# Two input buffers and later gate products in the middle stage, earlier loads of attention rows in the last stage

## The edit

In the middle stage the three inputs get a second buffer: attention output and x in the space that the attention stage's own inputs held, the gate in a new tile. The load of chunk 1 is issued at the start of the stage, that of chunk c + 2 after the store of chunk c's x1. TensorE projects chunks 0 and 1 first; the gate products are cut off `rest` and come behind the projection of chunk c + 2. In the last stage the attention rows have semaphores of their own, and their next load is issued when their buffer's transposes are done, no longer behind the store.

```diff
+        spent = flat[:, 0:sum(sizes[0:2])].bitcast(F32)
+        self.o_in = [x.rearrange("p (m t) -> p m t", t=CH) for x in (o_in, spent[:, 0:MQ * CH])]
+        self.x_in = [x.rearrange("p (t d) -> p t d", d=D) for x in (x_in, spent[:, MQ * CH:])]
+        self.g_in = [g_in.rearrange("p (t d) -> p t d", d=D), None]
...
+        weights.g_in[1] = sb("g_in1", [P, TT, D])[:]
...
+            load(sp, 1)
             store_x1(0)
-            load(sp, 1)
+            load(sp, 2)
             for c in range(NCH - 2):
                 store_x1(c + 1)
-                load(sp, c + 2)
+                if c + 3 < NCH:
+                    load(sp, c + 3)
                 store_rest(c)
...
-                pe.wait_ge(loaded, 48 * (c + 1))
+                pe.wait_ge(loaded[c % 2], 48 * (c // 2 + 1))
...
                 last.then_inc(wT_done, 1)
+
+            def gates(c):
                 pe.wait_ge(wT_ready, c + 2)
...
             project(0)
+            project(1)
             for c in range(NCH - 1):
-                project(c + 1)
                 rest(c)
+                if c + 2 < NCH:
+                    project(c + 2)
+                gates(c)
             rest(NCH - 1)
+            gates(NCH - 1)
...
             for i in range(NCH // 2 - 1):
                 for u in range(2):
+                    sp.wait_ge(t_done, KO * (2 * i + u + 1))
+                    inputs.load_heads(sp, 2 * i + 2 + u, u)
+                for u in range(2):
                     store(2 * i + u, u)
                     inputs.load(sp, 2 * i + 2 + u, u)
-                    inputs.load_heads(sp, 2 * i + 2 + u, u)
...
             def turn(i, u):
-                pe.wait_ge(loaded[u], 48 * (i + 1))
+                pe.wait_ge(inputs.heads_loaded[u], 16 * (i + 1))
...
-                    dve.wait_ge(loaded[u], 48 * (i + 1))
+                    dve.wait_ge(loaded[u], 32 * (i + 1))
```

More of the change, by code:

```diff
@@ L1443, in __init__ @@
         self.dram = dram
-        self.o_in = o_in.rearrange("p (m t) -> p m t", t=CH)
-        self.g_in = g_in.rearrange("p (t d) -> p t d", d=D)
-        self.x_in = x_in.rearrange("p (t d) -> p t d", d=D)
+        spent = flat[:, 0:sum(sizes[0:2])].bitcast(F32)
+        self.o_in = [x.rearrange("p (m t) -> p m t", t=CH) for x in (o_in, spent[:, 0:MQ * CH])]
+        self.x_in = [x.rearrange("p (t d) -> p t d", d=D) for x in (x_in, spent[:, MQ * CH:])]
+        self.g_in = [g_in.rearrange("p (t d) -> p t d", d=D), None]
         self.oT = sb("oT", [P, MQ, D])
@@ L1454, in __init__ @@
         self.w_loaded = sem("e_w_loaded")
-        self.loaded = sem("e_loaded")
+        self.loaded = [sem(f"e_loaded{i}") for i in range(2)]
         self.tables = sem("e_tables")
@@ L1471, in tokens @@
             return self.dram[name].rearrange("(c t p) d -> c p t d", t=TT, p=P)[ds(c, 1)].rearrange("a p t d -> p (a t) d")
-        sp.dma_start(self.o_in, self.dram["o0T"][:, :, ds(c * CH, CH)].rearrange("m p t -> p m t")).then_inc(self.loaded, 16)
-        sp.dma_start(self.g_in, tokens("g")).then_inc(self.loaded, 16)
-        sp.dma_start(self.x_in, tokens("x")).then_inc(self.loaded, 16)
+        sp.dma_start(self.o_in[c % 2], self.dram["o0T"][:, :, ds(c * CH, CH)].rearrange("m p t -> p m t")).then_inc(self.loaded[c % 2], 16)
+        sp.dma_start(self.g_in[c % 2], tokens("g")).then_inc(self.loaded[c % 2], 16)
+        sp.dma_start(self.x_in[c % 2], tokens("x")).then_inc(self.loaded[c % 2], 16)
 def middle_phase(nc, sem, dram, ident, half, weights):
@@ L1594, in project @@
                     for m in range(MQ):
-                        last = pe.matmul(ps_s[t % 2][:], o_in[:, m, t * P:(t + 1) * P], oT[:, m, :], start=(m == 0), stop=(m == MQ - 1))
+                        last = pe.matmul(ps_s[t % 2][:], o_in[c % 2][:, m, t * P:(t + 1) * P], oT[:, m, :], start=(m == 0), stop=(m == MQ - 1))
                     last.then_inc(s_done, 1)
@@ L1730, in add @@
                     dve.wait_ge(s_done, TT * c + t + 1)
-                    dve.tensor_tensor(x1[:, t, :], ps_s[t % 2][:], g_in[:, t, :], ALU.mult).then_inc(s_used, 1)
+                    dve.tensor_tensor(x1[:, t, :], ps_s[t % 2][:], g_in[c % 2][:, t, :], ALU.mult).then_inc(s_used, 1)
                     dve.wait_ge(s_used, TT * c + t + 3)
-                    dve.tensor_tensor(x1[:, t, :], x1[:, t, :], x_in[:, t, :], ALU.add).then_inc(x1_ready, 1)
+                    dve.tensor_tensor(x1[:, t, :], x1[:, t, :], x_in[c % 2][:, t, :], ALU.add).then_inc(x1_ready, 1)
             def norm(c):
@@ L2412, in __init__ @@
         self.loaded = [sem(f"h_loaded{i}") for i in range(2)]
+        self.heads_loaded = [sem(f"h_heads_loaded{i}") for i in range(2)]
     def load_weights(self, sp):
@@ L2423, in load_heads @@
         sp.dma_start(self.o_in[u][:], self.dram["o1"].rearrange("(c t p) d -> c p t d", t=TT, p=P)[ds(c, 1)]
-                     .rearrange("a p t d -> p (a t) d")).then_inc(self.loaded[u], 16)
+                     .rearrange("a p t d -> p (a t) d")).then_inc(self.heads_loaded[u], 16)
 def finish_phase(nc, sem, dram, ident, out, inputs):
```

## The computation

```python
x = L0_attn_x
xn = _layernorm(x)
s = _L0_attn_ref(xn, ...)               # its last step: out @ w_o.T, 1024 -> 512
g = _silu(_L0_ffn_ref(xn, ...))
x = x + s * g                           # x1 in the kernel
xn = _layernorm(x)
s = _L1_attn_ref(xn, wq, wk, wv, wo)    # q, k, v = xn @ w.T, rope on q and k, chunked attention,
                                        # last step: out @ wo.T, 512 -> 512
g = _silu(_L1_ffn_ref(xn, A, B, Wr, br))  # low = xn @ A; scores = softmax(xn @ Wr + br); gate = sum(low * scores @ B)
return x + s * g
```

## The kernel as it stood

| | |
|---|---|
| time before, median of 3 | 2746.51 us (2740.61 to 2748.51) |
| profiled execution, its own time | 2742.68 us |
| profiled execution, its span | 2740.9 us |
| mean granted TensorE clock | 0.948 |
| PE busy | 2390.5 us, 87% of the span |
| DVE busy | 1241.3 us, 45% |
| ACT busy | 930.7 us, 34% |
| middle stage: first projection starts at | 1675.2 us |
| last stage: first turn starts at | 2637.7 us |

### Its profile

One profiled execution on the slowest core, in us unless ns is written; L12 is line 12 of the kernel. 1 busy time (PEld: TensorE's weight loads), 2 busy tenths in 40 slices (PEclk: granted clock), 3 DMA queues, 4 the chain that ended last, 5 costly groups with the idle time before them and its releaser, 6 DMA issues. The chain is left out here.

```text
span 2740.9 us, 45944 instructions
## 1 busy us (share of the span) xinstructions
PE 2390.5 (87%) x19342; PEld 1141.3 (42%) x19342; DVE 1241.3 (45%) x2609; ACT 930.7 (34%) x1616; POOL 749.7 (27%) x749
## 2 busy tenths in 40 slices
PE   7999939999978999999499996898648888888866
PEld 3444424444433444444155552444324444444333
DVE  2332151100143333331267774244568888888712
ACT  1111121001021111110177771122417777777730
POOL 0111011102225222222244441111334434434400
PEclk9999969999989999999799998899869999999988
DMA  6000010010033111000422212331294444444222
GB/s 222 31 31 31 16 69 12 23 35 20 16 121 92 46 39 39 16 16 16 131 91 85 86 59 103 131 125 63 84 183 71 69 70 79 78 77 69 41 98 92
DMA packets 128271, 190.32 MB, mean 69 GB/s; under 512 B 40833, under 2 KB 63105, under 8 KB 126529
## 3 DMA queue, kind: packets, MB, share of 16 engines
q1 hardware_dynamic: 125952, 183.20, 25.6%
q10 hardware_dynamic: 2112, 4.19, 0.4%
HBM read 127.05 MB, written 60.29 MB: 68 GB/s over the span
## 5 line engine op out<-in xcount | busy, mean ns | idle before, releaser
L903 PE MATMUL c_ps_c<-conv_in,c_wT 128*128 128x512 f16 x2304 | 510.9, 382 | 2.5 <-DVE c_wT L1071 2.5
L2329 DVE TENSOR_REDUCE f_chunk_max<-f_ps_a 128x64 f32<-128x1024 f32 x320 | 319.5, 1032 | 63.2 <-PE f_ps_a L2073 40.8
L903 PEld LDWEIGHTS c_ps_c<-conv_in,c_wT 128*128 128x128 f16 x2304 | 223.2, 98 | 281.3 <-issue 16.8
L2200 ACT ACTIVATE f_probs<-f_ps_s 128x512 f32<-128x512 f32 x576 | 305.4, 603 | 99.1 <-PE f_ps_s L2112 46.3
L2073 PE MATMUL f_ps_a<-f_ka,f_qa 128*32 128x512 bf16 (+3 forms) x3072 | 199.6, 339 | 57.7 <-DVE f_chunk_max L2329 25.1
L2104 PE MATMUL f_ps_s<-f_qs,f_ks 128*32 128x512 bf16 x2304 | 208.5, 383 | 23.7 <-ACT f_qs L2191 14.6
L1344 ACT ACTIVATE d_probs<-d_ps_s,d_shift 128x512 f32<-128x512 f32 (+3 forms) x384 | 196.4, 583 | 82.6 <-PE d_ps_s L1283 72.3
L2126 PE MATMUL f_ps_o<-f_probs,f_v 128*32 128x512 f32 (+3 forms) x1536 | 150.7, 490 | 25.8 <-ACT f_probs L2200 25.7
L624 PE MATMUL b_ps<-b_xb,b_wT 128*128 128x512 f32 x320 | 139.9, 597 | 17.9 <-DMA b_xb<-xnT 17.9
L1278 PE MATMUL d_ps_s<-conv_in 128*64 128x512 f16 (+3 forms) x768 | 125.6, 329 | 27.1 <-DMA d_temp<-in_key_temp 27.1
L1294 PE MATMUL d_ps_o<-d_probs,conv_in 128*64 128x512 f32 (+3 forms) x768 | 146.0, 488 | 0.0
(11 more groups left out here) (263 smaller groups left out, 3680.8 us busy)
## 6 DMA issues: line engine op xcount, KB each, us to landing
f_qa<-qk SPq DMA_DIRECT2D x96, 128.0 KB, 3.8
f_qs<-qk SPq DMA_DIRECT2D x96, 128.0 KB, 4.4
conv_in<-q_parts SPq DMA_DIRECT2D x8, 1024.0 KB, 5.3
o0T<-d_stage SPq DMA_DIRECT2D x16, 512.0 KB, 2.6
conv_in<-o0T SPq DMA_DIRECT2D x4, 2048.0 KB, 10.3
qk<-e_part SPq DMA_DIRECT2D x12, 640.0 KB, 4.9
rows<-in_qc_w SPq DMA_DIRECT2D x4, 1536.0 KB, 7.6
c_rows<-in_qc_w SPq DMA_DIRECT2D x4, 1536.0 KB, 8.0
```

Of the source, the lines that this page charges most:

```text
L903: last = pe.matmul(ps_c[n % 2][:], wT[m % 2][:, w, i * TAPS + a, :], conv_in[:, x, i, b, h * CH + a:h * CH + a + CH], start=(i == 0 and a ...
L2200: act.activation(probs[m % HELD][:, :, at:at + P], bank_of["s", i, n][:].rearrange("p (h n) -> p h n", n=P), ACT.Exp, scale=HD1 ** -0.5).t ...
L2329: dve.tensor_reduce(chunk_max[:, qt - 2, :, at:at + w // CHUNK], src.rearrange("p h (c k) -> p h c k", k=CHUNK), AX.X, ALU.max).then_inc(a ...
```

## A guess before measuring

TensorE's own list of work was taken to set the end of both stages. Middle stage 33 us plus last stage 29 us made 62 us off 2746.5, that is 2684 us, range 2672 to 2700.

## On the chip

Change in run time: -2.4%.

The changed kernel takes 2680.27 us (median of 4 runs, 2676.25 to 2680.92) against 2745.18 us before (4 runs): ratio 0.9762, 95% interval 0.9744 to 0.9779, 64.9 us less by the medians.

The account below looks back on a forecast made before the run.

Parts of the forecast that it names:

- Second input buffers: Middle stage, chunk 1's projection: inputs load behind chunk 0's projection, so 17.15 us of waiting go and about 2 more.
- Later gate products: Middle stage, chunks 0 and 1: weight wait of 6.25 us goes, eight records cost about 4 us less; 10 us each.
- A new wait of 3 us for VectorE, twice: Middle stage, projection of chunk c + 2: waits for VectorE to empty its banks after two tiles; 3 us lost, twice.
- Middle stage, 33 us in all: Sum for the middle stage: 17 + 2 + 20 - 6 = 33 us saved.
- Last stage: two waits of 14.5 us, 29 us: Last stage: both 14.5 us waits for attention rows go, 29 us saved.
- The rows land 11 us after their issue, inside a projection of 13.9 us: Last stage: attention rows issued at the end of the first turns, about 2643, land within the 13.9 us projection.
- The way to the other side: Both stages: VectorE holds TensorE some 15 us twice, denser work lowers the clock, some 40 us more: 2755 us; slower 0.02.

## Afterwards

### Why the prediction was right

The main cause: TensorE's own list set the end of both stages, and the change took its waits out of that list. Before, it stood still for 17.15 us ahead of chunk 1's projection, 6.25 and 7.08 us ahead of the gate products of chunks 0 and 1, and twice 14.5 us ahead of turns in the last stage, 59.5 us together; after, none of these is left, against new waits of 2.48 and 3.31 us for VectorE and twice 1.17 us for ScalarE, where 0.65 us stood before. Each part applied alone gave its share: 18.6 us for the second input buffers, 13.3 us for the later gate products, 30.8 us for the last stage; the whole gave 64.9 us, from 2745.18 to 2680.27. Forecast were 62 us off and 2684 us. That the profiled executions differ by just 62.0 us is in part luck: the last stage gave 4.2 us more than forecast, and the stretches that nobody edited took 4.1 us more, which is within their variation from run to run. The steps, one by one:

**Second input buffers: 17 us of waiting and 2 us of clock.** Right. The two projections now run in 57 us without a gap, and the first `rest` (the turning and further projecting of chunk 0) begins 20.2 us earlier, counted from the stage's first projection. Waiting was 17.15 of these; the other 3.0 are the two projections, 59.8 us before and 56.8 after. The granted clock over chunk 1's projection was 0.92 and is 1.00.

**Later gate products: 10 us each for chunks 0 and 1, of which 4 because TensorE is warm.** The size was near, the reason half wrong. The waits of 6.25 and 7.08 us went, and the products themselves became 3.1 us shorter (8.01 to 4.87). But in the kernel before with TensorE kept busy by spare matmuls through the wait, the products still took 7.38 and 6.26 us, only 0.6 and 1.8 us less. From the start of the first of the eight records to that of the fifth it was 4.4 us there as before, though the first four ran at full clock: the fifth waits until ScalarE has emptied the first bank, and ScalarE has three copies and a table load of 1.28 us in its list between the weights and the first gate. That is ScalarE's share of the 3.1 us: its wait, 2.45 us at full clock, is 1.17 in the changed kernel, 1.3 us less in each chunk. The other 1.8 us are the clock, and in chunk 0 of the filled run 1.2 of them did not come, because its last four records ran at a granted clock of 0.62. The list of ScalarE is read from the timelines; no run moved the copies. Behind a projection the copies are long done; the table load is still seen there, in ScalarE's timeline of the changed kernel:

```profile
1793.29 1.28 ACT L1694 ACT_TABLE_LOAD   x1 [22.41 <-PE e_ps_y L1636]
1794.58 1.08 ACT L1694 ACTIVATE e_gate<-e_ps_y 128x512 f32<-128x512 f32 x2
```

It begins only when the first product is done, and TensorE waits 1.17 us for it. The Trainium skill, page "ScalarE: Activation LUTs", section "What ACT_TABLE_LOAD costs", measures about 1283 ns for the load itself; the trace agrees with its 1.28 us.

**A new wait of 3 us for VectorE, twice.** Right in size, 2.48 and 3.31 us, and for the reason given: VectorE ends the rotation (the store of the rotated parts is issued at 1771.63, 9.7 us after `rest`) and normalises before it empties the first bank. What was left out is what such a wait sets off. The windows of the changed kernel over the two waits, and over the projection behind the second (length; busy us and records of PE, PEld, DVE, ACT, POOL; granted clock, DMA share, GB/s):

```profile
1775.87:1778.35 2.48, 0.00 (x1) 0.01 (x1) 2.36 (x6) 0.00 (x0) 0.00 (x0) 1.00 1.02 341
1838.95:1842.26 3.31, 0.00 (x1) 0.00 (x1) 2.63 (x6) 0.00 (x0) 0.52 (x1) 0.85 1.02 342
1842.26:1850.00 7.74, 7.74 (x12) 3.31 (x13) 1.96 (x3) 0.00 (x0) 0.00 (x0) 0.62 0.00 0
1850.00:1859.00 9.00, 9.00 (x23) 3.98 (x22) 1.39 (x2) 0.00 (x0) 0.00 (x0) 1.00 0.00 0
```

Through the shorter wait the clock stayed at 2.4 GHz; in the longer one it fell to 1.2 GHz, came back only within the next 7.74 us, and the half projection took 16.89 us instead of 14.00. So chunk 0 gained 7.2 us and chunk 1 only 4.6. With that the wait cost nearly twice its own length. The size of this price varies: with the later gate products alone a wait of 3.30 us in the same place was followed by a half projection of 15.60 us. The Trainium skill, page "TensorE: Matmul & The Clock Gate", section "Part 1: The HAM clock gate (the "warmup" mystery)", says that "the default state is throttled, and activity releases the throttle"; the granted clock of these rows, 0.85 without work, 0.62 and then 1.00 with it, agrees.

**Middle stage, 33 us in all.** Measured 32.9 (330.73 to 297.79 us). The buffers were put at 19 us and gave 20.2, the gate products less their new waits at 14 and gave 11.8 (7.2 and 4.6); the 0.9 left lie behind them, where the wait for the next stage's loads was 22.25 us instead of 23.58, a difference that no run ties to an edit.

**Last stage: two waits of 14.5 us, 29 us.** Too small by 4 us: the stage went from 103.2 to 70.0 us, 33.2 less. The waits were read from the rows, but the work behind them was taken as it stood. It ran at a granted clock of 0.50 and 0.56 in the turns, which took 3.68 and 3.29 us and now take 1.91 each; the projection behind the first took 14.35 and takes 13.90. That this is the clock and not the rows' late arrival was shown by the kernel before with spare matmuls in the waits: with every load as late as before its turns took 1.97 us, and its stage 99.0 us, 4.2 less, of which 3.5 lie behind the spare matmuls. The forecast had counted just this for the middle stage and forgotten it here.

**The rows land 11 us after their issue, inside a projection of 13.9 us.** Right with room to spare: issued without gate and x beside them they landed in at most 7.4 us. The forecast's reason, though, named only the earlier issue. With the early issue but a turn that waits for all three inputs, the kernel took 2708.59 us, and both turns waited 11.7 to 11.8 us for x, which is issued behind the store. With the separate semaphore alone, and the rows issued where they were, it took 2745.45 us beside 2744.06 before: no gain. Most of the stage's gain needs both.

**The way to the other side, VectorE 15 us late and the clock down through denser work.** Neither came. (The 40 us that the forecast put on the clock were worked out from no row.) The waits were 2.5 and 3.3 us, and the mean granted clock rose from 0.948 to 0.956: here it fell behind waits, not behind density.

### What to carry to other kernels

A wait on the engine whose list sets the end is worth its length plus what the engine runs slower behind it: read the granted clock of the work that follows, and price both. An early load helps only if the consumer waits for that load alone; look at which of several inputs is issued last, and whether one semaphore binds the early one to it (here the early issue alone gave 5 us of 33). When work is moved away from a wait, follow the next engine's list too: the gate products became quicker in good part because ScalarE had its copies behind it by then.

### What the runs showed of the hardware that was not expected

The length of a wait alone did not tell whether TensorE's granted clock fell behind it. In the changed kernel a wait of 2.48 us left it at 1.00, and one of 3.31 us let it fall and cost 2.9 us more in the matmuls behind it. With the waits filled, though, two waits of 2.45 us each were followed by four records at 0.62 in one chunk and at 1.00 in the next, and a wait of 2.23 us by 5.27 us at 0.68. Float32 transposes ran at both levels: the same 16 records took 3.68 us at a granted clock of 0.50 behind a wait of 14.5 us, and 1.91 us at 1.00 right behind a projection. And the four loads of attention rows, 1 MB each, landed after 6.0 to 10.8 us (median 9.1) when two of them were issued right behind gate and x, and after 5.2 to 7.4 us (median 6.8) when none was.
